# ScalarE's order and tables in the routing, a bank of negated maxima, places of quad 7, of the next turn's values and statistics, shared shifted copies

## The diff under test

- Local attention: `loc_nmT` of the first head group lies in bank 3 (it was in bank 4 in layer one and 5 in layer two), and `loc_sT` takes its banks in the order 1, 2, 0, 3.
- FAVOR attention: quad 7 is scored at `raws` and multiplied with the values at `sums` of layer two (they were at `sums` and `nmT`); its projection stands one step earlier.
- The shifted copies into `hT`: VectorE makes the lower 64 partitions, ScalarE the upper 64; ScalarE made both.
- The next turn's input moments stand ahead of layer one's centering on VectorE; they stood behind it.
- Next turn's input: `hT` is copied ahead of `xnT`, and its second early `loc_v` product stands behind `att_v` in a bank of its own ring; it stood right behind the first.
- ScalarE: a one-element Gelu, Exp, Silu and Exp is placed ahead of the stages that use these tables. In the routing the order is part 1, Silu gates, early value, `wT`, spread of `att_v`, first widened weights, part 2; it was part 1, part 2, spread, gates, `wT`, widened weights. GpSimd makes part 3 behind its first product `xw`; it made it ahead.

Left out of the diff below are the counts of semaphores, the prologue of turn 0 and the waits that follow from the split copies.

```diff
@@ -237,15 +237,15 @@
         FAVOR_AT = {(0, "raws"): 0, (0, "sums"): 1, (0, "rb", 0): 2, (0, "rb", 2): 3,
-                    (0, "mean"): 4, (0, "var"): 5, (0, "gain"): 6, (1, "sums"): 7}
+                    (0, "mean"): 4, (0, "var"): 5, (0, "gain"): 6, (1, "raws"): 7}
         FAVOR_PV = {(0, "sums"): 0, (0, "rb", 0): 1, (0, "rb", 2): 2, (0, "nmT"): 3,
-                    (0, "var"): 4, (0, "gain"): 5, (0, "out"): 6, (1, "nmT"): 7}
+                    (0, "var"): 4, (0, "gain"): 5, (0, "out"): 6, (1, "sums"): 7}
         ORDER = [EX] + list(range(EX))
 
-        RINGS = {"short": range(0, 6), "long": range(6, 8), "quad": range(0, 4), "norm": range(4, 8), "rows": [4, 7, 5, 6], "wide": [4, 5, 6, 0], "wide1": [4, 5, 7, 0],
-                 "five": range(0, 5), "seven": [0, 1, 2, 3, 4, 7, 5], "acc": [6], "tail": [7, 5], "spare": [7]}
+        RINGS = {"short": range(0, 6), "long": range(6, 8), "quad": range(0, 4), "norm": range(4, 8), "rows": [3, 7, 3, 6], "wide": [4, 5, 6, 0], "wide1": [4, 5, 7, 0],
+                 "five": range(0, 5), "seven": [0, 1, 2, 3, 4, 7, 5], "acc": [6], "tail": [7, 5], "spare": [7], "late": [5]}
         RING_OF = {"favor_pv": "long", "att_pv": "tail", "loc_ss": "long",
...
@@ -255,7 +255,7 @@
         def job(name, k, freed_by, count, ahead=0):
-            ring = ("quad", "wide", "quad", "wide1")[k // 4] if name == "loc_max" else "long" if (name, k) in LONG else RING_OF[name] if name in RING_OF else "short"
+            ring = "late" if (name, k, ahead) == ("loc_v", 1, 1) else ("quad", "wide", "quad", "wide1")[k // 4] if name == "loc_max" else "long" if (name, k) in LONG else RING_OF[name] if name in RING_OF else "short"
             i = RINGS[ring][turns_of[ring] % len(RINGS[ring])]
...
@@ -306,7 +306,7 @@
                         job("loc_sT", 4 * k + i, "loc_p", 4 * k + i + 1)
-                if l == 1 and n == 3:
+                if l == 1 and n == 2:
                     job("favor_out", 0, "favor_res", 1)
...
@@ -333,14 +333,14 @@
             job("glu_out", l, "x1" if l else "glu_x", 1)
-        job("xnT", 0, "hT", 2, ahead=1)
-        for j in range(EARLY):
-            job("loc_v", j, "loc_v", j + 1, ahead=1)
+        job("xnT", 0, "xnT", 1, ahead=1)
+        job("loc_v", 0, "loc_v", 1, ahead=1)
         job("xn2T", 0, "xn2T", 1)
         job("att_v", 0, "att_v", 1)
+        job("loc_v", 1, "loc_v", 2, ahead=1)
         def weight_job(q):
...
@@ -478,15 +478,15 @@
 
-                pool.wait_ge(sem["att_part2"], now("att_part2", 1))
-                nc.gpsimd.tensor_tensor(parts[:, :, 2, :], arest, parts[:, :, 1, :],
-                                        ALU.subtract).then_inc(sem["att_part3"], 1)
-
                 for q in range(1, EX + 1):
                     nc.gpsimd.tensor_tensor(xw[q % 2], xn2T[:], wide_w[q % 2], ALU.mult).then_inc(sem["moe_xw"], 1)
+                    if q == 1:
+                        pool.wait_ge(sem["att_part2"], now("att_part2", 1))
+                        nc.gpsimd.tensor_tensor(parts[:, :, 2, :], arest, parts[:, :, 1, :],
+                                                ALU.subtract).then_inc(sem["att_part3"], 1)
 
...
@@ -745,7 +750,7 @@
                         t = b * SEQ
-                        for i in range(4):
+                        for i in (1, 2, 0, 3):
                             pe.wait_ge(*freed("loc_sT", 4 * k + i))
...
@@ -894,7 +901,7 @@
                     turn_input(it + 1)
-                    early_values(it + 1)
+                    early_value(it + 1, 0)
                 pe.wait_ge(*freed("xn2T"))
...
@@ -916,6 +923,8 @@
                 last.then_inc(sem["att_v_ps"], 1)
+                if it + 1 < TURNS:
+                    early_value(it + 1, 1)
                 def expert_gate(q):
...
@@ -1071,8 +1080,8 @@
                 act.wait_ge(sem["xnT_ps"], now("xnT_ps", 1))
+                shifted(bank_of("xnT"), "hT", 0)
                 A(xnT[:], bank_of("xnT")[:], ACT.Copy).then_inc(sem["xnT"], 1)
-                shifted(bank_of("xnT"), "hT", 0)
 
...
@@ -1147,10 +1156,10 @@
                         A(lp[k % 8], bank_of("loc_sT", k)[:, 0:LSPAN], ACT.Exp).then_inc(sem["loc_p"], 1)
+                    A(warm[:], W["ident"][:, 0:1], ACT.Gelu)
                     for b in range(G):
                         act.wait_ge(sem["loc_x"], now("loc_x", 2 * l + b + 1))
-                        A(hT[0:64, b, 0:SEQ], xB[0:64, t], ACT.Copy).then_inc(sem["glu_h"], 1)
                         A(hT[64:P, b, 1:SEQ + 1], xB[64:P, t], ACT.Copy).then_inc(sem["glu_h"], 1)
...
@@ -1171,11 +1180,11 @@
                               bias=b1s[0:m, 7 + 2 * c:8 + 2 * c]).then_inc(sem["glu_gate"], 1)
-                    if l:
-                        A(warm[:], W["ident"][:, 0:1], ACT.Exp)
+                    A(warm[:], W["ident"][:, 0:1], ACT.Exp)
                     if l == 0:
                         act.wait_ge(sem["glu_x"], now("glu_x", 1))
-                        shifted(xB, "hT", 2)
+                        A(hT[64:P, :, 1:SEQ + 1], xB[64:P, :].rearrange("p (b t) -> p b t", b=G), ACT.Copy).then_inc(
+                            sem["hT"], 1)
 
...
@@ -1183,8 +1192,6 @@
                 A(x1[:].rearrange("p t d -> p (t d)"), bank_of("glu_out", 1)[:], ACT.Copy).then_inc(sem["x1"], 1)
-                if it + 1 < TURNS:
-                    early_value(it + 1, 1)
                 act.wait_ge(sem["xn2T_ps"], now("xn2T_ps", 1))
...
@@ -1196,11 +1203,7 @@
                 A(parts[:, :, 0, :], aqk, ACT.Copy).then_inc(sem["att_part1"], 1)
-                act.wait_ge(sem["att_rest"], now("att_rest", 1))
-                A(parts[:, :, 1, :], arest, ACT.Copy).then_inc(sem["att_part2"], 1)
-                act.wait_ge(sem["att_v_ps"], now("att_v_ps", 1))
-                act.wait_ge(sem["favor_pv"], now("favor_pv", 8))
-                spread_values("att_v")
+                A(warm[:], W["ident"][:, 0:1], ACT.Silu)
                 def gates(q):
...
@@ -1215,9 +1218,16 @@
                 gates(0)
+                if it + 1 < TURNS:
+                    early_value(it + 1, 1)
                 act.wait_ge(sem["route_T_ps"], now("route_T_ps", 1))
                 A(wT, bank_of("route_T")[0:3 * EX, 0:256].bitcast(BF16), ACT.Copy).then_inc(sem["route_T"], 1)
+                act.wait_ge(sem["att_v_ps"], now("att_v_ps", 1))
+                act.wait_ge(sem["favor_pv"], now("favor_pv", 8))
+                spread_values("att_v")
                 widen(1)
+                act.wait_ge(sem["att_rest"], now("att_rest", 1))
+                A(parts[:, :, 1, :], arest, ACT.Copy).then_inc(sem["att_part2"], 1)
                 gates(1)
...
@@ -1463,10 +1474,15 @@
                                         ALU.add).then_inc(sem["loc_x"], 1)
-
+                        dve.wait_ge(sem["loc_x"], now("loc_x", n + 1))
+                        V.tensor_copy(hT[0:64, b, 0:SEQ], xB[0:64, t]).then_inc(sem["loc_lo"], 1)
+
+                    if l == 0 and it + 1 < TURNS:
+                        input_moments(it + 1)
                     if l == 0:
                         dve.wait_ge(sem["glu_mean_ps"], now("glu_mean_ps", l + 1))
-                        dve.wait_ge(sem["glu_h"], now("glu_h", 4))
+                        dve.wait_ge(sem["glu_h"], now("glu_h", 2))
+                        dve.wait_ge(sem["loc_lo"], now("loc_lo", 2))
                         V.tensor_tensor(cen[:].rearrange("p (b t) -> p b t", b=G), hT[:, :, 0:SEQ],
...
@@ -1478,8 +1494,6 @@
                         link(ins)
-                    elif it + 1 < TURNS:
-                        input_moments(it + 1)
                     dve.wait_ge(sem["glu_var_ps"], now("glu_var_ps", l + 1))
...
@@ -1541,6 +1555,9 @@
                                                ALU.add, ALU.add).then_inc(sem["glu_x"], 1)
+                        dve.wait_ge(sem["glu_x"], now("glu_x", 1))
+                        V.tensor_copy(hT[0:64, :, 0:SEQ], xB[0:64, :].rearrange("p (b t) -> p b t", b=G)).then_inc(
+                            sem["glu_lo"], 1)
 
```

More of the change, by code:

```diff
@@ L45 @@
     "final_ps": 1,
-    "x_kept": 1, "xnT": 1, "hT": 4, "favor_qk": 2, "favor_sq": 2, "favor_phi": 8, "favor_sums": 2, "att_sums": 2,
+    "x_kept": 1, "xnT": 1, "hT": 3, "favor_qk": 2, "favor_sq": 2, "favor_phi": 8, "favor_sums": 2, "att_sums": 2,
     "loc_sq": 16, "loc_ss": 2, "loc_rT": 2, "loc_v": 8, "loc_nmT": 4, "loc_p": 32,
-    "glu_h": 8, "glu_sq": 2, "glu_gain": 1, "glu_gate": 6,
+    "glu_h": 4, "glu_sq": 2, "glu_gain": 1, "glu_gate": 6,
     "xn2T": 1, "att_qk": 2, "att_part1": 1, "att_part2": 1, "att_nmT": 1, "att_p": 32, "route_exp": 1, "moe_silu": 18,
@@ L54 @@
     "loc_c": 16, "loc_sum": 2, "loc_rs": 2, "loc_qk": 16, "loc_mx": 16, "loc_nm": 4,
-    "loc_rec": 8, "loc_o": 8, "loc_x": 4,
+    "loc_rec": 8, "loc_o": 8, "loc_x": 4, "loc_lo": 4, "glu_lo": 1,
     "glu_cen": 1, "glu_var": 2, "glu_rs": 2, "glu_hn": 1, "glu_gs": 3, "glu_as": 3, "glu_hid": 6, "glu_x": 1,
@@ L534, in favor_query, with early_value @@
```

(22 more changed lines are left out.)

## What the kernel has to compute

```python
xn = layernorm(x)
x = x + favor_attention(xn) + local_ffn(xn)
xn = layernorm(x)
x = x + softmax_attention(xn) + mixture_of_experts(xn)
```

## Baseline

| what | value |
|---|---|
| time, median of 3 runs (lowest, highest) | 2227.73 us (2225.33, 2232.55) |
| the profiled execution: its time, its span | 2232.31 us, 2230.5 us |
| mean granted TensorE clock | 0.941 of full |
| busy: TensorE products | 1846.4 us, 83% |
| busy: VectorE, ScalarE, GpSimd | 1322.2 us, 776.0 us, 272.5 us |
| ScalarE's table loads, each of six places | 8 times, 1.283 us each |
| chain that ended last, by engine | PE 50%, DVE 28%, ACT 8%, SyncE's queue 6%, issue 4%, DMA 4% |
| ScalarE waiting at the maxima's rows (L1144) for TensorE | 102.4 us |
| VectorE waiting at L1455 (`res`) for TensorE | 21.2 us |

### Its profile

The page is one execution under the profiler, slowest core; times in us unless marked ns, Lnnn a source line. Parts: engine busy times, 40 slices in busy tenths (PEclk is TensorE's granted clock), DMA queues, the critical chain, the costliest instruction groups (busy, mean ns, idle before and its releaser), DMA issues.

```text
span 2230.5 us, 43273 instructions
## 1 busy us (share of the span) xinstructions
PE 1846.4 (83%) x18116; PEld 1070.3 (48%) x18116; DVE 1322.2 (59%) x2712; ACT 776.0 (35%) x1441; POOL 272.5 (12%) x222
## 2 busy tenths in 40 slices
PE   1788898888888888888988879788898888988877
PEld 1355444554454544545445455354444554444644
DVE  1566457675476654766547655656556665476644
ACT  0322343323432335223352333522443324523234
POOL 0101102101011011010210101101111101021010
PEclk9999899999998999989999999999999999999889
DMA  4000200002000020000200011000200002000020
GB/s 174 1 6 2 29 2 11 1 2 29 2 11 1 2 29 7 6 1 6 25 7 7 2 16 15 6 6 2 27 5 6 6 2 29 2 6 1 2 29 7
DMA packets 27476, 29.77 MB, mean 13 GB/s; under 512 B 3524, under 2 KB 25844, under 8 KB 26740
## 3 DMA queue, kind: packets, MB, share of 16 engines
q1 hardware_dynamic: 27284, 27.01, 6.3%
HBM read 12.06 MB, written 2.36 MB: 6 GB/s over the span
## 4 chain that ended last, share of the span: by engine, by line
PE 50%; DVE 28%; ACT 8%; SPq 6%; issue 4%; DMA 4%; POOL 0%; ACTq 0%; DVEq 0%
SPq L430 5%; PE bank L726 5%; PE bank L948 4%; DMA phi<-parts 4%; PE bank L938 3%; PE bank L758 3%; PE bank L923 3%; DVE ls L1444 2%; DVE ftm L1370 2%; DVE parts L1380 2%; PE bank L1037 2%; DVE lmx L1432 2%; PE bank L961 2%; DVE lc L1426 2%; PE bank L664 2%
## 5 line engine op out<-in xcount | busy, mean ns | idle before, releaser
L1605 DVE TENSOR_REDUCE amx<-bank 128x2 f32<-128x512 f32 x256 | 163.0, 685 | 69.5 <-PE bank L961 69.5
L1593 DVE TENSOR_TENSOR mh<-bank,silu 128x512 f32<-128x512 f32 x144 | 98.8, 691 | 149.8 <-PE bank L938 112.3
L1209 ACT ACTIVATE silu<-bank 128x512 f32<-128x512 f32 x144 | 84.2, 597 | 268.8 <-PE bank L923 256.7
L948 PEld LDWEIGHTS bank<-w_mw,mh 128*128 128x128 f32 x1152 | 144.8, 201 | 27.1 <-issue 27.1
L923 PE MATMUL bank<-xn2T,w_mw 128*128 128x512 f32 x288 | 153.1, 657 | 0.0
L948 PE MATMUL bank<-w_mw,mh 128*128 128x128 f32 x1152 | 151.7, 287 | 0.0
L1624 DVE RECIPROCAL ftm<-bank 128x512 f32<-128x512 f32 x16 | 53.7, 3357 | 165.2 <-PE bank L1044 165.2
L664 PE MATMUL bank<-hT,w_wqkv 128*128 128x512 f32 x256 | 119.0, 602 | 17.2 <-ACT hT L1069 11.0
L1432 DVE TENSOR_REDUCE lmx<-bank 128x4 f32<-128x512 f32 x128 | 79.5, 684 | 87.3 <-PE bank L726 87.3
L1444 DVE RECIPROCAL ls<-bank 128x256 f32<-128x256 f32 x64 | 112.1, 1751 | 23.8 <-PE bank L778 23.8
L466 POOL TENSOR_TENSOR lc<-lc,ls 128x512 f32<-128x512 f32 x32 | 41.0, 1280 | 679.7 <-DVE lc L1402 679.7
(11 more groups left out here) (283 smaller groups left out, 3682.4 us busy)
## 6 DMA issues: line engine op xcount, KB each, us to landing
phi<-parts SPq DMA_DIRECT2D x96, 64.0 KB
lc<-parts SPq DMA_DIRECT2D x96, 64.0 KB
w_mw<-in_mw SPq DMA_DIRECT2D x3, 1152.0 KB
x_in<-in_x SPq DMA_DIRECT2D x8, 256.0 KB, 2.7
out<-res SPq DMA_DIRECT2D x8, 256.0 KB, 2.3
w_wqkv<-in_wqkv SPq DMA_DIRECT2D x1, 1536.0 KB
w_w<-in_w SPq DMA_DIRECT2D x1, 682.0 KB
mh<-in_rotary SPq DMA_DIRECT2D x1, 512.0 KB
```

The lines of the kernel that those rows point to most:

```text
L948: last = mm(bank_of("final")[:, t], mh[:, (2 * q + i) % 4, t], W["mw2"][:, ORDER[q], i, :], start=(q == 0 and j == 0 and i == 0), stop=Fal ...
L1209: A(silu[:, n % 2, :], bank_of("moe_g", n)[:], ACT.Silu).then_inc(sem["moe_silu"], 1)
L1593: V.tensor_tensor(mh[:, n % 4, :], bank_of("moe_u", n)[:], silu[:, n % 2, :], ALU.mult).then_inc(sem["moe_h"], 1)
L1605: V.tensor_reduce(amx[:, 2 * b:2 * b + 2, h], bank_of("att_max", n)[:].rearrange("p (t k) -> p t k", t=2), AX.X, ALU.max).then_inc(sem["at ...
```

## Measured

Run time went down by 1.7%.

The changed kernel takes 2190.14 us (median of 4 runs, 2186.68 to 2193.24) where the kernel before takes 2227.71 us: a ratio of 0.9828, 95% interval 0.9806 to 0.9851, 37.6 us less.

What follows compares the result with a forecast made beforehand. TensorE, busy 83% of the span, stalls at hand-overs to VectorE and ScalarE and in the routing. Gains of 8.7 us a turn less 2.5 for routing net 6.2, counted as 5.5, or 44 over eight turns: 2184 us, range 2158 to 2208.

Steps and rivals of the forecast that it cites:

- Negated maxima in bank 3: Local attention: the negated maxima need not wait for the second batch of reductions; 1.7 us in layer two, about 1.0 in layer one.
- Input moments ahead of the centering: Layer one, VectorE: the variance's root no longer stands behind the next turn's moments, so TensorE's 1.26 us wait goes.
- The exponential's table ahead of its use: ScalarE: loading the exponential's table before it is needed gains 0.5 us a turn.
- Shared shifted copies: Copies into `hT` split between VectorE and ScalarE: gain of 0.6 us between the layers and 0.4 in layer two, per turn.
- Quad 7 out of VectorE's chain: FAVOR attention, layer two: taking quad 7 out of VectorE's chain gains 0.6 us a turn.
- The projection one step earlier: FAVOR attention: fills VectorE's 2.65 us idle time and brings the output product forward by 1.6 us a turn.
- One value less ahead of the second norm's transposes: Next turn's input: one early value product fewer ahead of the second norm's transposes gains 1.0 us a turn.
- Routing: Some 6 us of weights' wait and slow products go, but TensorE waits about 6 at first maxima, then runs slowly: 2.5 lost.
- The way to end slower that was feared: Routing: later second and third parts leave a transfer gap, maxima start 7 us later each turn, 2240 us; slower given 0.04.

## Review

### Why the prediction was right in the time and wrong in several of its terms

The forecast of 2184 us, 2158 to 2208, held the measured 2190.1. It had 5.5 us a turn and the traces show 4.6 in seven turns and 12.3 in the last, less 5.2 at the start. That the total came so near is in part luck, as the terms show.

The main cause of the 37.6 us is the bank of the negated maxima's rows. With the old banks and the old order of the scores' banks put back, and all else changed, the kernel took 2223.3 us: 33.1 of the 37.6 us went. The transposes of the negated rows had waited 29.3 us in all for reductions that they don't need, only because their bank held scores still being reduced. The rest of the change sums to little: it has two more gains that were run, and two losses. Banks and order were put back together, so their shares are not shown.

- **Negated maxima in bank 3.** Predicted 1.7 and 1.0 us a turn, 22 us in eight. The mechanism held and the size was short: 33.1 us. In the stages around the wait 3.4 us a turn were measured, 27 us in eight; the rest lies in other stages, where the clock was lower (0.942 in all against 0.952, and 18.1 us more busy time for the same products). The new order leaves 5.5 us of wait behind, because in layer two it begins with the very bank that is still to be copied.
- **Input moments ahead of the centering.** Predicted 1.26 us for seven turns, 9 us. With them put back the kernel took 10.6 us more. Right.
- **The exponential's table ahead of its use.** Predicted 0.5 us a turn; without it the kernel took 8.5 us more, 0.93 us a turn for the load and up to 1.78 where the clock fell too. Twice as large as predicted.
- **Shared shifted copies.** Predicted 0.6 and 0.4 us a turn. Between the layers a turn became 0.66 us shorter, between the second layer's two centering products 0.44. Read from the traces only, not run.
- **Quad 7 out of VectorE's chain.** Predicted a gain of 0.6 us a turn. This step failed in its sign: with the quad's scores and value products put back in their old places the kernel took 2172.4 us, 17.8 less. What was predicted did come, nearly: behind the head sums a turn is 0.46 us shorter with the move. What the prediction put at nothing is the price on TensorE: the scores' place ahead of the sums of squares makes the stretch up to the head sums 1.92 us longer, by the scores' own products and by a wait of 1.15 us of the value products for ScalarE's squares, because the list of banks serves the quad first. That makes 1.5 of the 2.2 us a turn that 17.8 us are; the rest lies in other stages and was not isolated.
- **The projection one step earlier.** Predicted 1.6 us. VectorE's idle 2.65 us ahead of the residual sum went, and 2.78 us appeared ahead of the reciprocal that waits for the next sums, which the projection now precedes. From VectorE's reciprocal for the FAVOR attention to the output product one turn went from 17.51 us (734.74 to 752.25) to 16.76 (727.39 to 744.15), so 0.75 at most. Not run alone.
- **One value less ahead of the second norm's transposes.** Predicted 1.0 us a turn; the stretch to the router fell by 0.71, and was given back: TensorE now waits 1.87 us for the norm there, and the router's and the queries' products run at the lower clock (1.87 and 3.32 us, where 1.06 and 1.96 stood before). So the first stack transfer is issued 7.36 us after the router's product instead of 6.54, and the first maxima start 32.52 us after it instead of 31.85.
- **Routing.** Predicted that TensorE would arrive early at the first maxima, wait about 6 us for the stacks and then run slowly, plus 2.5 us a turn. That held: 5.57 us of wait in one turn, 34.1 in all eight, after 14.1, and from the router's product to the maxima's rows a turn grew by 2.2 us (66.56 to 68.75). Only a part of it comes from ScalarE's order: with the old order of ScalarE and GpSimd put back, the kernel took 2177.4 us, so the new order costs 12.7 us, 1.8 us in a turn's stage behind the maxima. Ahead of them it won nothing: 20.5 us of waits for ScalarE around the weights became 6.1, and the maxima started no earlier. The way to end slower that was feared, maxima 7 us later a turn, did not come; they start 0.7 later. What bounds the stretch is the 24 transfers of the stacks: with four left out, the first maxima came 4.0 us earlier a turn and the kernel took 2150.5 us.

The effects run alone, 33.1 + 10.6 + 8.5 - 12.7 - 17.8, sum to 21.7 us. The other 15.9 are left for the shared copies, the projection, the norm, and the clock, where the parts act on each other; they were not told apart. One piece can be placed. The stretch from the first layer's output product to layer two shrank most of all, by 3.04 us a turn; the input moments explain 1.35 of it and the shared copies 0.66. TensorE is busy for 168.9 us in it over eight turns, after 181.1 for the same products, and 167.7 with the moments put back, so this fall does not come from the moments; what brought it was not run.

The errors of the terms offset each other: the bank and the table gave more than thought, quad 7 and the projection less. That is luck, and it is what the good total rests on.

### What to carry to other kernels

A list of banks is a list of waits. Look for a writer whose bank is still being read by work that it has nothing to do with, and give out banks in the order in which the engine runs, or a moved piece takes a bank that its neighbours need. Where a list goes round, check for every layer which bank an order really begins with. Before shortening a wait, ask which transfer ends last behind it: time won ahead of a transfer's landing is lost, and the idle time comes back in a place where the low clock behind it is no longer hidden. Fill idle time only where the filling engine is idle too: quad 7 filled nothing on TensorE.

### What the runs showed of the hardware beyond what was expected

Short waits can cost TensorE more than their own length. Putting the old banks back brought 29.3 us of waits in 16 pieces of up to 2.1 us and took away at least the 5.5 us for the copy out of bank 3, so under 24 us of waiting net; the time rose by 33.1 us, as the busy time for the same 18116 products rose from 1835.0 to 1853.1 us. The same wait does not always bring the low clock. With the exponential's table loaded at its use, all seven turns have the same waits of 1.49 and 0.58 us in that stage, but the granted clock there is 0.87 in three and 1.00 in four. And a stage can slow down though nothing was changed in it, as the one behind the first maxima did with the old banks (36.77 us a turn after 36.23). So the traces show that waits and clock went together; how much clock one wait costs they do not.

After waits of 4.28 us (the weights) and 5.57 us (the stacks), four products took 3.78 us instead of 1.88, and sixteen 3.78 instead of 1.95: half the rate. The Trainium skill, TensorE: Matmul & The Clock Gate, section What's actually happening, has the gate at full or half rate and nothing between; the durations here agree.

The windows of the routing in the changed kernel (from the router's product, from the weights' product, and from the first maxima on) show the granted clock in each. Behind the length stand the busy times of TensorE's products, its weight loads, VectorE, ScalarE and GpSimd, then the granted clock (0.83 in the first line), the DMA share and GB/s.

```profile
770.40:783.40 13.00, 12.24 (x38) 6.67 (x39) 8.41 (x35) 6.20 (x11) 0.00 (x0) 0.83 0.17 28
783.40:803.20 19.80, 14.27 (x56) 7.54 (x56) 4.15 (x6) 6.88 (x13) 7.17 (x5) 0.97 0.53 62
803.20:840.40 37.20, 36.99 (x188) 20.21 (x189) 26.03 (x42) 8.36 (x14) 5.09 (x4) 0.92 0.00 1
```

It is low ahead of the weights (0.83) and behind the stacks (0.92), where TensorE is busy, and high in the stretch that the transfers bound (0.97), where it gives nothing. In the kernel before the same three stretches have 0.95, 0.85 and 1.00: the low clock lay where the transfers hid it.
